# Pre-norm block with per-token head attention: tile 0's keys in plain fp32, and the later loads in ScalarE's queue

### What does this kernel compute?

```python
def attn(x):                                   # B, S, E = 4, 1024, 512; H = 16 heads, D = 32
    q, k, v = ((x @ W.T + b).reshape(B, S, H, D) for W, b in ((Wq, bq), (Wk, bk), (Wv, bv)))
    q, k = rope(q), rope(k)                    # the same rotation for every head of a token
    qk = einsum('bshd,bstd->bsht', q, k) / sqrt(D)      # heads attend to heads, within one token
    out = einsum('bsht,bstd->bshd', softmax(qk), v)
    return swapaxes(out, 1, 2).reshape(B, S, E) @ Wo.T + bo
x = x + attn(layernorm(x))
w = where(weight >= 0, 1, -1) * mean(abs(weight), axis=1, keepdims=True)
x = x + layernorm(x) @ w.T + bias
```

### Which lines change?

Tile 0's transposed activations are copied out of PSUM as they are (x_raw), and tile 0's keys, and the first half of its queries, are multiplied in plain fp32 with the weights as they were loaded. The high parts of the key weights are now both made by ScalarE, and all low parts of key and value weights by VectorE. The loads of the FFN and output weights, of the residual tiles and of the bias rows bo and fb are issued by ScalarE in its own queue, between its computations. The order of work is changed on all engines, and some PSUM banks with it; on TensorE the output projection of tile 3 and the last weighted sum come earlier.

```diff
+        x_raw = sb("x_raw", E)
...
-        projected, alpha_ps = [b0, b1, b2, b1], b3
-        ffn_ps, last_ffn_ps = [b0, b2, b3], [b0, b1]
+        projected, alpha_ps = [b0, b1, b2, b3], b0
+        ffn_ps, last_ffn_ps = [b1, b2, b0], [b3, b1]
...
# SyncE
             load_x(3)
-            sp.wait_ge(w_lo_done["q"], PARTS["q"])
-            sp.dma_start(stage["f"][:], wf[0]).then_inc(w_ld["f"][0], 16)
-            sp.wait_ge(w_lo_done["k"], PARTS["k"])
-            sp.dma_start(stage["o"][:], wo[0]).then_inc(w_ld["o"][0], 16)
             move_values(0)
             move_values(1)
-            load_res(0)
-            load_res(1)
-            row(fb_row, fb, fb_ld)
-            row(bo_row, bo, bo_ld)
-            load_res(2)
-            load_res(3)
             move_values(2)
...
# ScalarE
+            def load_signs():
+                act.wait_ge(w_lo_done["q"], PARTS["q"])
+                act.wait_ge(q_mm, 1)
+                act.dma_start(stage["f"][:], wf[0]).then_inc(w_ld["f"][0], 16)
+
+            def load_out_weights():
+                act.wait_ge(w_lo_done["k"], PARTS["k"])
+                act.wait_ge(k_mm, 1)
+                act.dma_start(stage["o"][:], wo[0]).then_inc(w_ld["o"][0], 16)
+
+            def load_res(t):
+                act.dma_start(x_res[t][:], res[t]).then_inc(x_res_ld[t], 16)
+
+            def load_row(dst, src, ld):
+                act.dma_start(dst[:], src.partition_broadcast(P)).then_inc(ld, 16)
...
             xT_high(0)
+            split_hi("k", 0)
             split_hi("k", 1)
-            normal1(1)
...
             normal1(2)
+            load_signs()
+            load_out_weights()
+            keys_diagonal(1)
             xT_high(2)
+            exponent(0)
+            load_res(0)
+            load_row(bo_row, bo, bo_ld)
+            load_res(1)
+            load_row(fb_row, fb, fb_ld)
             normal1(3)
-            keys_diagonal(1)
-            exponent(0)
             magnitudes()
+            exponent(1)
+            xT_high(3)
+            probs_diagonal(0)
             split_hi("o", 0)
             split_hi("o", 1)
-            xT_high(3)
-            exponent(1)
-            probs_diagonal(0)
             keys_diagonal(2)
             probs_diagonal(1)
             keys_diagonal(3)
             exponent(2)
+            load_res(2)
+            load_res(3)
             oT_high(0)
...
# GpSimd
-            split_lo(pool, "k", 0)
...
-            split_lo(pool, "v", 1)
...
-            abs_sum()
+            abs_sum_rest()
             query_bias(2)
             residual(0)
+            key_bias(3)
             residual(1)
-            key_bias(3)
             query_bias(3)
-            abs_sum_rest()
             residual(2)
...
# VectorE
+            def x_as_is():
+                dve.wait_ge(xT_tr, 1)
+                dve.tensor_copy(x_raw[:], t_ps[:]).then_inc(x_raw_done, 1)
...
             stats1(0)
             normal1(0)
-            split_hi("k", 0)
+            x_as_is()
+            xT_low(0)
+            split_lo(dve, "k", 0)
             stats1(1)
-            xT_low(0)
+            normal1(1)
             split_lo(dve, "k", 1)
             split_lo(dve, "q", 0)
+            xT_low(1)
+            split_lo(dve, "q", 1)
             keys_T(0)
...
+            stats1(3)
+            split_lo(dve, "v", 1)
             maxima(0)
...
# TensorE
+            def as_is(dst, n, part, done=None):
+                pe.wait_ge(w_ld[n][part], 16)
+                pe.wait_ge(x_raw_done, 1)
+                for c in (FRONT, BACK)[part]:
+                    last = pe.matmul(dst[:], cols(x_raw, c), chunk(stage[n], c), start=(c == 0), stop=(c == KC - 1))
+                if done is not None:
+                    last.then_inc(done, 1)
...
             keep_warm(6)
-            hi_hi_front(k_ps[0], 0, "k")
-            keep_warm(6)
-            hi_hi_back(k_ps[0], 0, "k")
-            lo_hi(k_ps[0], 0, "k")
+            as_is(k_ps[0], "k", 0)
+            keep_warm(4)
+            as_is(k_ps[0], "k", 1, k_mm)
+            as_is(q_ps[0], "q", 0)
             x_T(1)
-            hi_lo(k_ps[0], 0, "k", k_mm)
-            hi_hi_front(q_ps[0], 0, "q")
-            hi_hi_front(k_ps[1], 1, "k")
-            hi_hi_front(q_ps[1], 1, "q")
-            hi_hi_back(k_ps[1], 1, "k")
-            hi_hi_back(q_ps[0], 0, "q")
-            hi_hi_back(q_ps[1], 1, "q")
-            lo_hi(q_ps[0], 0, "q")
-            lo_hi(k_ps[1], 1, "k")
-            hi_lo(q_ps[0], 0, "q", q_mm)
-            hi_lo(k_ps[1], 1, "k", k_mm)
-            lo_hi(q_ps[1], 1, "q")
-            hi_lo(q_ps[1], 1, "q", q_mm)
-            x_T(2)
+            hi_hi(k_ps[1], 1, "k", ALL, True)
+            hi_hi(q_ps[0], 0, "q", BACK)
+            lo_hi(q_ps[0], 0, "q", BACK)
+            lo_hi(k_ps[1], 1, "k", ALL)
+            hi_lo(k_ps[1], 1, "k", ALL, k_mm)
+            hi_lo(q_ps[0], 0, "q", BACK, q_mm)
+            hi_hi(q_ps[1], 1, "q", ALL, True)
+            lo_hi(q_ps[1], 1, "q", ALL)
+            hi_lo(q_ps[1], 1, "q", ALL, q_mm)
             scores(0)
             pe.wait_ge(k_turned, 1)
             value(0)
+            x_T(2)
+            scores(1)
             pe.wait_ge(q_turned, 1)
             value(1)
-            scores(1)
...
             out_project(1)
-            y_T(0)
+            attend(3)
             pe.wait_ge(v_done, 3)
             out_project(2)
-            attend(3)
+            y_T(0)
             pe.wait_ge(v_done, 4)
-            alpha()
+            out_project(3)
             y_T(1)
             pe.wait_ge(x1_done, 1)
+            alpha()
+            pe.wait_ge(x1_done, 2)
             ffn(0)
-            pe.wait_ge(x1_done, 2)
-            out_project(3)
             y_T(2)
             pe.wait_ge(x1_done, 3)
             ffn(1)
+            y_T(3)
             pe.wait_ge(alpha_done, 1)
             ffn(2)
-            y_T(3)
+            pe.wait_ge(x1_done, 4)
+            last_ffn(0)
             pe.wait_ge(y_done, 1)
-            last_ffn(0)
-            pe.wait_ge(x1_done, 4)
             last_ffn(1)
```

More of the change, by code:

```diff
@@ L107, in build @@
             sem(n) for n in ("bn1_done", "ag1_done", "var1_done", "bn2_done", "ag2_done", "var2_done"))
-        xT_lo_done, q_turned, k_turned = (
-            sem(n) for n in ("xT_lo_done", "q_turned", "k_turned"))
+        x_raw_done, xT_lo_done, q_turned, k_turned = (
+            sem(n) for n in ("x_raw_done", "xT_lo_done", "q_turned", "k_turned"))
         qT_done, kT_done, v_done, res_done, x1_fb_done = (
@@ L150, in weight @@
                 sp.dma_start(stage[n][:, SPLITS[n][part]], w[part]).then_inc(w_ld[n][part], 16)
-            def row(dst, src, ld):
-                sp.dma_start(dst[:], src.partition_broadcast(P)).then_inc(ld, 16)
             def load_x(t):
                 sp.dma_start(x_in[t][:], x[t]).then_inc(x_in_ld[t], 16)
-            def load_res(t):
-                sp.dma_start(x_res[t][:], res[t]).then_inc(x_res_ld[t], 16)
             def move_values(t):
@@ L185, in _ @@
             weight("v", wv, 1)
-            row(bv_row, bv, bv_ld)
+            sp.dma_start(bv_row[:], bv.partition_broadcast(P)).then_inc(bv_ld, 16)
             load_x(3)
-            sp.wait_ge(w_lo_done["q"], PARTS["q"])
-            sp.dma_start(stage["f"][:], wf[0]).then_inc(w_ld["f"][0], 16)
-            sp.wait_ge(w_lo_done["k"], PARTS["k"])
-            sp.dma_start(stage["o"][:], wo[0]).then_inc(w_ld["o"][0], 16)
             move_values(0)
             move_values(1)
-            load_res(0)
-            load_res(1)
-            row(fb_row, fb, fb_ld)
-            row(bo_row, bo, bo_ld)
-            load_res(2)
-            load_res(3)
             move_values(2)
@@ L215, in split_hi @@
                 act.wait_ge(w_ld[n][part if n != "o" else 0], 16)
-                if (n, part) == ("k", 1):
-                    act.wait_ge(w_hi_done["k"], 1)
                 act.activation(w_hi[n][:, at], stage[n][:, at], ACT.Copy).then_inc(w_hi_done[n], 1)
@@ L237, in xT_high @@
             def xT_high(t):
-                act.wait_ge(xT_tr, t + 1)
+                if t == 0:
+                    act.wait_ge(x_raw_done, 1)
+                else:
+                    act.wait_ge(xT_tr, t + 1)
                 if t >= 2:
@@ L242, in xT_high @@
                     act.wait_ge(v_mm, t - 1)
-                act.activation(xT_hi[t % 2], t_ps[:], ACT.Copy).then_inc(xT_hi_done, 1)
+                act.activation(xT_hi[t % 2], x_raw[:] if t == 0 else t_ps[:], ACT.Copy).then_inc(xT_hi_done, 1)
             def diagonal(t, dst, src, zeroed, src_done, read, done):
@@ L318, in _ @@
             oT_high(2)
+            probs_diagonal(3)
             centre2(0)
-            probs_diagonal(3)
+            oT_high(3)
             centre2(1)
             yT_high(0)
-            oT_high(3)
+            centre2(2)
+            yT_high(1)
             alpha()
-            yT_high(1)
-            centre2(2)
             yT_high(2)
@@ L392, in _ @@
```

(97 more changed lines are left out.)

### What did one profiled run look like?

How to read it: one execution, slowest core, us unless ns; L and a number is a source line. 1 busy time by engine, 2 the same in 40 slices (tenths; PEclk the granted TensorE clock), 3 DMA queues, 4 the chain that set the end, 5 groups by cost and what they waited for, 6 DMA issues and landing times.

```text
span 89.1 us, 1516 instructions; the slowest of 8 cores (85.0 to 89.1 us)
## 1 busy us (share of the span) xinstructions
PE 76.2 (86%) x568; PEld 60.2 (68%) x568; DVE 57.9 (65%) x108; ACT 43.9 (49%) x65; POOL 47.3 (53%) x41
## 2 busy tenths in 40 slices
PE   5967977999979949999999996895999999994750
PEld 5956846887758727888768683764887677872740
DVE  4743753997761679689977306958993960599460
ACT  6002239599100998959991096393497540202000
POOL 7920995494999300099908999300744615085000
PEclk9999999999999999999999999999999999999669
DMA  2979999822998319259983037036000000300611
GB/s 15 261 129 329 335 290 284 318 86 77 309 206 331 127 36 204 45 84 160 200 228 126 0 118 117 8 118 102 15 7 0 0 0 0 118 0 0 235 59 59
DMA packets 12582, 11.44 MB, mean 128 GB/s; under 512 B 8864, under 2 KB 9248, under 8 KB 12320
## 3 DMA queue, kind: packets, MB, share of 16 engines
q1 hardware_dynamic: 12576, 11.36, 47.2%
HBM read 9.26 MB, written 2.10 MB: 127 GB/s over the span
## 4 chain that ended last, share of the span: by engine, by line
PE 32%; DMA 23%; DVE 12%; issue 10%; POOL 9%; ACT 8%; SPq 4%; POOLq 0%; DVEq 0%
PE b L636 14%; DMA bo_row<-in_bo 9%; DMA stage_k<-in_wk 7%; DMA v_mem<-v_b 6%; PE b L640 6%; PE b L750 3%; ACT p_diag L253 3%; POOL wv_lo L134 3%; PE o_ps L731 2%; PE t_ps L689 2%; ACT k_diag L253 2%; PE b L746 2%; SPq L159 2%; POOL kT L349 2%; POOL wk_lo L134 2%
## 5 line engine op out<-in xcount | busy, mean ns | idle before, releaser
L253 ACT ACTIVATE k_diag<-kT 32x512 f32<-32x512 f32 x16 | 10.1, 628 | 4.2 <-POOL kT L349 4.0
L349 POOL TENSOR_TENSOR kT<-k_raw,small 128x512 f32<-128x512 f32 x4 | 6.3, 1576 | 10.3 <-DVE k_raw L492 10.3
L253 ACT ACTIVATE p_diag<-probT 32x512 f32<-32x512 f32 x16 | 10.1, 629 | 3.4 <-DVE probT L539 3.2
L387 POOL TENSOR_TENSOR x_res<-x_in,fb_row 128x512 f32<-128x512 f32 x4 | 5.1, 1286 | 12.0 <-DVE x_in L544 12.0
L636 PE MATMUL b<-wk_hi,xT 128*128 128x512 f32 x32 | 8.9, 405 | 1.4 <-ACT wk_hi L218 0.7
L636 PE MATMUL b<-wv_hi,xT 128*128 128x512 f32 x32 | 8.4, 404 | 0.7 <-POOL wv_lo L134 0.7
L636 PE MATMUL b<-wq_hi,xT 128*128 128x512 f32 x32 | 8.5, 398 | 0.0
L636 PE MATMUL b<-wo_hi,oT 128*128 128x512 f32 x32 | 8.4, 404 | 0.0
L653 PE MATMUL b<-two_over_e 128*128 128x128 f32 x46 | 7.3, 326 | 1.1 <-DVE two_over_e L555 1.1
L349 POOL TENSOR_TENSOR qT<-q_raw,small 128x512 f32<-128x512 f32 x4 | 7.4, 1839 | 1.3 <-DVE q_raw L486 1.3
L636 PEld LDWEIGHTS b<-wk_hi,xT 128*128 128x128 f32 x32 | 5.8, 187 | 3.1 <-ACT wk_hi L218 0.9
(11 more groups left out here) (72 smaller groups left out, 159.7 us busy)
## 6 DMA issues: line engine op xcount, KB each, us to landing
x_in<-in_x SPq DMA_DIRECT2D x4, 256.0 KB, 9.0
stage_k<-in_wk SPq DMA_DIRECT2D x2, 512.0 KB, 7.2
stage_q<-in_wq SPq DMA_DIRECT2D x2, 512.0 KB, 10.0
stage_v<-in_wv SPq DMA_DIRECT2D x2, 512.0 KB, 11.9
stage_q<-in_wf SPq DMA_DIRECT2D x1, 1024.0 KB, 8.0
stage_k<-in_wo SPq DMA_DIRECT2D x1, 1024.0 KB, 10.1
v_mem<-v_b SPq DMA_DIRECT2D x4, 256.0 KB, 2.0
v_t<-v_mem SPq DMA_DIRECT2D x4, 256.0 KB, 4.0
```

What stands on the lines that cost most here:

```text
L253: last = act.activation(dst[t % 2][quad, r * E:(r + 1) * E], src[quad, :], ACT.Copy)
L349: return pool.tensor_tensor(dst[:].rearrange("p (n h) -> p n h", h=H), src[:].rearrange("p (h n) -> p n h", h=H), small[:, at].unsqueeze(1 ...
L387: pool.tensor_tensor(x1_fb[t][:], x1[t][:], fb_row[:], ALU.add).then_inc(x1_fb_done, 1)
```

### How long did it take before?

| | before |
|---|---|
| time, median of 2 runs | 93.28 us (92.95 to 93.61) |
| profiled execution: its own time / span of its slowest core | 91.35 us / 89.1 us |
| spans of the 8 cores | 85.0 to 89.1 us |
| PE (TensorE matmul) busy | 76.2 us, 86% of the span |
| DVE (VectorE) busy | 57.9 us, 65% |
| ACT (ScalarE) busy | 43.9 us, 49% |
| POOL (GpSimd) busy | 47.3 us, 53% |
| DMA | 11.44 MB, mean 128 GB/s |

### What did the forecast say?

TensorE, busy 86% of the span, was taken to bound the kernel, so only its waits could give time. Gains 1.2 + 2.2 + 1.0 = 4.4 us; 93.3 - 4.4 = 88.9, say 89.0 us, range 86.5 to 92.0.

### Faster or slower?

Run time went down by 3.1%.

The changed kernel takes 88.49 us (87.65 to 88.86, 11 runs) beside 91.72 us (90.46 to 94.17, 10 runs) for the kernel before: a ratio of 0.969, 95% interval 0.963 to 0.974, so 2.9 us or 3.1% faster. Some executions of the kernel before fell in a slower state of the chip; they count in its median and range, and the ratio and the gain leave them out. The forecast was 89.0 us, but from 93.28 us, the median of the first two runs; the gain was put at 4.4 us and is 2.9 us.

A forecast was written before the change was run, and what follows sets the result against it.

The forecast's parts named there:

- Front: Up to scores(1): key_bias(1) and the diagonal of tile 1's keys come earlier, so TensorE's 1.2 us wait before scores(1) goes.
- Plain fp32: Tile 0's keys and half its queries: 2.3 us more TensorE work, filling a stretch where it idles or warms itself.
- Middle: Rows loaded early bring key_bias(3), exponent(2) and the first oT_high several us sooner; both attend waits go, 2.2 us.
- End: Last FFN product: out_project(3) moves earlier, tile 3's layer norm hides behind ffn(1) and ffn(2); 1.0 of 1.8 us waits gained.
- the clock: Last slices: a denser tail could also keep TensorE's clock, which falls there; named with the range, no size of its own.

### Why was the prediction right in its direction and too high in its gain?

**The main cause of the measured 3.1%** is two things of about equal weight. (1) The new order of the end: the output projection of the last tile comes ahead of the FFN products, so its layer norm hides behind them, and TensorE's clock no longer falls there. With this order alone the kernel before became 1.55% faster (1.4 us; interval 0.3 to 2.8%), and the change without it kept a gain of 1.55%. (2) The new order of the front and middle together with the second queue. With only the loads moved to ScalarE's queue, the kernel before gained nothing that can be measured (ratio 0.998). With the new orders and all loads in SyncE's queue nothing was gained either (1.002): the end was as short as in the changed kernel, and the middle lost as much.

The link is one step of GpSimd's: it adds the bias to the keys of the last tile. In the kernel before and in the changed one, on each of their eight cores, the output projection of tile 1 started 12.6 to 12.7 us after that step, and so it did with all loads in SyncE's queue (12.9 us on one core). The step started at 49.6 us before, at 48.9 in the changed kernel and at 51.6 with one queue, on the slowest core of each. What delays it with one queue is SyncE's list: a load behind the move of the values waits for that move. The new order makes this move later, which sent the landing of the bo row, which GpSimd must have first, from 47.0 to 50.2 us; from ScalarE's queue it landed at 38.5 us. It was no faster under way (7.7 us, against 8.1 and 7.0 from SyncE's queue): it was issued earlier. The Trainium skill ("Trainium Kernel Development and Optimization", Key Constraints) says that issuing from several engines only saves the sequencer's issue time, since all queues run on the same DMA engines. The time under way agrees; but where one list stands in waits, a second queue was worth 3.4% of the time here (1.002 against 0.969), and the measurement decides.

**Front, forecast 1.2 us, measured none.** The step that failed: that the wait of scores(1) for tile 1's diagonal would go and the time with it. The wait went. But the low half of the value weights, taken from GpSimd, came as late from VectorE, whose list there is nearly full: value(0) waits 1.0 us for it, scores(0) 0.7 us for tile 0's queries, and key(2) starts at 34.14 us, before at 33.97. The sum counted the waits that go and not the list that takes over the work.

**Plain fp32, counted as 2.3 us more work in a stretch with idle time, no net effect.** The effect held: tile 0's part was done about when it was before (scores(0) at 24.5 and 24.2 us). The size did not: a product cost about 0.9 us start to start, not the 1.13 us that were read from a single one with its fill. With the split products put back in the changed kernel its ratio was 0.973 (0.967 to 0.980) against 0.969: plain fp32 was worth at most a few tenths of a per cent.

**Middle, forecast 2.2 us, measured 0.7.** The path was right: the key bias of the last tile set the time, as said above. The step that failed: that this key bias would come several us sooner once GpSimd need not wait for the bo row. It came 0.7 us sooner (48.9 against 49.6). The wait that was read from the profile was only what ended last; the row being there, GpSimd's own list was next. Its key bias of tile 2 came 3.5 us later than before (41.4 against 37.9), since VectorE in its new order turned those keys later, and a sum for the FFN scale (1.3 us) and a residual of 2.27 us stood ahead of the last key bias. Of the 2.2 us that the weighted sums (attend) waited, 0.8 stayed, and scores(2) got a new wait of 0.8. With the residual and the sum moved behind the key bias this started at 46.2 us, the attends waited 0.3 us, and the ratio to the kernel before was 0.953 (0.947 to 0.958), on another chip than the changed kernel's 0.969. So more gain was to be had from GpSimd's order. How much of the forecast for the middle is in it stays open, as TensorE ran at 0.81 of its clock there; the part behind out_project(1) was 0.9 us shorter on all eight cores.

There was a second price, not in the forecast: ScalarE's loads run at the same time as the store of tile 0's values, which then landed after 7.0 us, and VectorE stood 2.4 us for the buffer.

```profile
37.94 0.69 DVE L507 TENSOR_TENSOR v_b<-b,bv_row 128x512 f32<-128x512 f32 x1 [2.35 <-DMA v_mem<-v_b]
```

In the kernel before, and in the changed one with all loads issued by SyncE, this store took 2.0 us. The Trainium skill ("DMA: Bandwidth & Descriptors", Queues, rings and completion order) says that each DMA engine goes round between the queues that have work for it. The trace agrees: 2.0 us without loads in the other queue, 7.0 us with them. It cost little in the end, as VectorE's new order is the larger delay: GpSimd's key bias of tile 2 started between 39.9 and 41.4 us on the eight cores, and with all loads in SyncE's queue between 40.0 and 40.7.

**End, forecast 1.0 us of waits, measured 2.4 us between the start of out_project(1) and the last matmul.** The 1.8 us of waits in the last product went, all of them, and 1.2 us came back ahead of attend(3). About half of the 2.4 us is a piece that the prediction named only as room in its range: the clock. In the kernel before TensorE's granted clock was 0.51 (1.2 GHz) over the last 3 us of the slowest core, after two idle stretches of 0.8 and 1.0 us; the last three groups of matmuls took 2.93 us, and 1.57 us at 2.4 GHz after the change. The eight cores of each execution part the two. From the start of out_project(1) to the end of the last matmul (us, lowest to highest of the eight cores):

| kernel | us |
|---|---|
| before | 22.4 to 23.7 |
| changed without its end | 22.4 to 23.7 |
| changed | 21.2 to 21.3 |
| before, with the end of the change | 21.2 to 21.3 |
| changed, split products put back | 21.2 to 21.3 |

The 22.4 us are the cores of the old order that kept the clock, three of eight in the kernel before; the longer ones are those where it fell, with the same two waits ahead. So the order as such is worth 1.2 us, near the 1.0 of the forecast, and the clock up to 1.3 us more on the cores where it fell, the slowest among them. Filling the idle stretches with small matmuls also kept the clock (1.00, 1.65 us for the same groups), but the fillers overran the waits by 0.85 us, and that kernel's ratio was 0.997 (0.991 to 1.003). Why some cores keep the clock through the same waits is not shown.

**The base.** The forecast time of 89.0 us was near 88.49 us partly by luck: the two runs it started from (93.28 us) lay above the later median, 91.72 us. By the ratio, 4.7% was forecast and 3.1% measured.

### What carries over to other kernels?

A wait shows who came last, not who comes next: before counting a wait as gained, read on in the list of the engine that waits, and ask when its next entries would run if the wait were nought. A load that waits for nothing does not belong in a list behind moves that wait for something, and a change that makes those moves later makes this dearer. In the last microseconds order the work so that TensorE has no gaps: here a stall there was paid twice on the slowest core, once as itself and once at half the clock.

### What did the runs show of the hardware that was not expected?

On the second chip TensorE had a third state. In the kernel with GpSimd's list reordered the granted clock was 0.81 from about 44 to 58 us, between the two levels, and the mean of all 8 cores was 0.962 to 0.967; it was nonetheless the fastest kernel of all. The kernel with fillers in the end shows it too, from 20 to 28 and from 44 to 50 us. Busy times and clock of that stretch, and eight products in it beside eight at full clock (2.14 us):

```profile
core 5: us, PE busy (x) PEld busy (x) DVE busy (x) ACT busy (x) POOL busy (x), PEclk, DMA share, GB/s
...
50.00:54.00 4.00, 4.00 (x44) 3.00 (x43) 2.56 (x5) 2.24 (x4) 4.00 (x4) 0.81 0.61 201
```

```profile
52.21 2.39 PE L646 MATMUL b<-wv_hi,xT 128*128 128x512 f32 x8
...
61.99 2.14 PE L646 MATMUL b<-wo_hi,oT 128*128 128x512 f32 x8
```

The Trainium skill ("TensorE: Matmul & The Clock Gate", Part 1) describes a peak-current limit that takes a whole die to 13/16 of the clock when several of its cores run dense matmuls. 13/16 is 0.81, and the cores of a die went together: from 44 to 58 us the four of one die had 0.81 or 0.82 and the four of the other 0.93 or 0.94, and with the fillers one die had 0.81 to 0.86 from 44 to 50 us and the other 1.00. That agrees. What set it off in these runs and not in those of the first chip was not tried.
